# A relational graph network on one core: record rows by DMA, picks two pairs ahead of their sums, and 7, 14 and 15 windows by layer instead of 5, 13 and 15

### Which function is being tuned?

```python
def _rgcn_conv(x, edge_index, edge_type, W, root, bias):
    src, dst = (edge_index[0], edge_index[1])
    x_src = x[src]
    out = x @ root + bias
    for r in range(N_REL):
        mask = (edge_type == r).astype(x.dtype)
        s = jax.ops.segment_sum(x_src * mask[:, None], dst, num_segments=N_NODES)
        c = jax.ops.segment_sum(mask, dst, num_segments=N_NODES)
        out = out + (s / jnp.maximum(c, 1.0)[:, None]) @ W[r]
    return out
# relu after layers 1 and 2; at the end: layernorm(x + out)
```

### Which lines change?

The first layer takes seven windows without gathers (two of them by buckets) and bins them itself, the second fourteen. The record rows are no longer spread by TensorE into PSUM: a new item `K` turns a window's records once on TensorE, VectorE copies them, they are written to DRAM, and each quad of rows is read back by a DMA that repeats it over the partitions (`rowb`). Picks run two pairs ahead of the sums, with three `gs` buffers instead of two, and the keys are made at their own pick.

```diff
-WINDOWS = (5, 13, 15)
+WINDOWS = (7, 14, 15)
@@ schedule: cost
         if it[0] == "T":
-            return 0.3, 0.0, 0.0
+            return 0.0, 0.0, 0.0
+        if it[0] == "K":
+            return 0.1, 0.3, 0.0
@@ schedule: the bucket windows
+        picked = []
+
+        def sums_of(keep):
+
+            while len(picked) > keep:
+                w, k = picked.pop(0)
+                dense.append(("D", w, k))
+                if k == ND - 1:
+                    dense.append(("F", w))
...
                 dense.append(("B", w, k))
-                if k:
-                    dense.append(("D", w, k - 1))
+                picked.append((w, k))
+                sums_of(2)
                 if k == 3:
                     dense.append(("G", w - 1))
-                while nxt and (many - len(nxt)) * (ND - 4) < many * (k + 1):
+                while nxt and k > 1 and (many - len(nxt)) * (ND - 6) < many * (k + 1):
                     dense.append(nxt.pop(0))
-                if k == ND - 3:
+                if k == ND - 5:
                     dense.append(("M", w))
                     if w + 1 in pl.binned[li]:
                         dense.append(("N", w + 1))
-            dense += [("D", w, ND - 1), ("F", w)]
+                if k == ND - 4 and w + 1 in pl.binned[li]:
+                    dense.append(("K", w + 1))
+        sums_of(0)
@@ the DMA queue's engine (SyncE)
+            def rows_in(li, it):
+
+                _, w, k = it
+                n, m = quad_no[li, w, k], len(pl.quads[k])
+                last = [j for j in range(n) if row_place[j] == row_place[n]]
+                if last:
+                    s, count = read[last[-1]]
+                    e.wait_ge(q[s], count)
...
+                e.wait_ge(q["s_rd"], 16 * (w - DN + 1))
+                a = pl.quads[k][0] * P
+                e.dma_start(spread_rows(n)[:, 0:m * P], r_dram[w][a:a + m * P].partition_broadcast(P)).then_inc(spread_landed(n)[0], 16)
...
+                    elif it[0] == "K":
+                        w = it[1]
+                        e.wait_ge(q["s_kc"], w - DN + 1)
+                        e.dma_start(r_dram[w].rearrange("(b p) -> b p", p=P), rect[:]).then_inc(q["s_rd"], 16)
+                    elif it[0] == "T":
+                        rows_in(li, it)
@@ TensorE
-        def pe_spread(e, li, it):
...
-            for j, b in enumerate(pl.quads[k]):
-                o = pl.slot0[w] + b
-                last = e.matmul(tbank(u)[:, j * P:(j + 1) * P], recr[:, o:o + 1].to_broadcast([P, P]), ident16[:],
-                                start=True, stop=True)
-            last.then_inc(q["s_bt"], 1)
+        def pe_turn_records(e, w):
+
+            n, o = pl.NK, pl.slot0[w]
             e.wait_ge(q["s_n1"], w + 1)
+            e.matmul(psB[0:n, 2 * P:3 * P], recr[:, o:o + n], ident16[:], start=True, stop=True).then_inc(q["s_kt"], 1)
@@ ScalarE and VectorE: the one-hots of a quad
-                e.wait_ge(q["s_bt"], n + 1)
+                e.wait_ge(*spread_landed(n))
...
-                    last = e.activation(oT[:, n % 2, b, 0:m * P], tbank(t_of[li, it])[:, 0:m * P], ACT.Abs, bias=dumpc[:, 4 + b:5 + b])
+                    last = e.activation(oT[:, n % 2, b, 0:m * P], spread_rows(n)[:, 0:m * P], ACT.Abs, bias=dumpc[:, 4 + b:5 + b])
@@ ScalarE: the copy of the picked rows
-                        if n > 1:
-                            e.wait_ge(q["s_bdn"], n - 1)
-                        e.activation(gs[:, n % 2, 0:2 * D * m], tbank(t_of[li, it])[:, 0:2 * D * m], ACT.Copy).then_inc(q["s_gv"], 1)
+                        if n > 2:
+                            e.wait_ge(q["s_bdn"], n - 2)
+                        e.activation(gs[:, n % 3, 0:2 * D * m], tbank(t_of[li, it])[:, 0:2 * D * m], ACT.Copy).then_inc(q["s_gv"], 1)
@@ VectorE: keys
                     elif it[0] == "B":
                         _, w, k = it
-                        if k + 1 < ND or w + 1 < pl.W[li]:
-                            keys(duo_no[li, w, k] + 1)
+                        keys(duo_no[li, w, k])
```

More of the change, by code:

```diff
@@ L127, in __init__ @@
         self.SCN = max(n * self.parts[p[0]] for n, p in zip(self.span, self.phases))
-        assert self.W[0] <= self.D
 def odd_rows(n, kind):
@@ L202, in schedule @@
             dense += xs + [("N", 0)]
-        for w in range(pl.D, W):
-            assert li
         for w in range(min(W, pl.D)):
@@ L213, in schedule @@
                     dense.append(("G", w - 1))
-                while nxt and (many - len(nxt)) * (NPC - 6) < many * (k + 1):
+                sooner = 4 if w + 1 == pl.D else 0
+                while nxt and (many - len(nxt)) * (NPC - 6 - sooner) < many * (k + 1):
                     dense.append(nxt.pop(0))
-                if k == NPC - 4:
+                if k == NPC - 4 - sooner:
                     dense.append(("M", w))
@@ L219, in schedule @@
                         dense.append(("N", w + 1))
+                if k == NPC - 7 and sooner and w + 1 in pl.binned[li]:
+                    dense.append(("K", w + 1))
                 if k == NPC - 2 and w + 1 == pl.D and w + 1 < W:
@@ L450, in rgcn_kernel @@
     quad_no, duo_no, made = {}, {}, {}
+    read, row_place = [], []
+    NRB = 3
     nd = na = 0
@@ L469, in rgcn_kernel @@
             elif it[0] == "T":
-                t_of[li, it] = len(t_uses)
                 quad_no[li, it[1], it[2]] = len(quad_no)
@@ L473, in rgcn_kernel @@
                 made[li, it[1], it[2]] = ("s_ot", nd) if by_dve(li, it) else ("s_oa", na)
-                t_uses.append(("s_ot", nd) if by_dve(li, it) else ("s_oz", na))
+                read.append(("s_ot", nd) if by_dve(li, it) else ("s_oz", na))
+                at = NRB if (it[1], it[2]) == (pl.D, 0) else sum(p < NRB for p in row_place) % NRB
+                row_place.append(at)
             elif it[0] == "B":
@@ L545, in rgcn_kernel @@
         small_counts = [w > 0 and pl.win[w][2] <= 2 for w in range(DN)]
+        r_dram = {w: nc.dram_tensor(f"r_dram{w}", [pl.parts[w] * P], F16).ap() for w in range(DN, W)}
         a_dram = [nc.dram_tensor(f"a_dram{w}", [P, NB * KD], U8 if small_counts[w] else F16).ap() for w in range(DN)]
@@ L602, in rgcn_kernel @@
         tmask = sb("tmask", [P, TH, NR], F16)
-        cinvr = sb("cinvr", [P, -(-DN // 3), P])
-        quarter = lambda w: 32 * (w % 3 if w < DN else (w - DN) % 3)
-        assert W - DN <= 3 * NR
+        cinvr = sb("cinvr", [P, -(-pl.W[0] // 3), P])
+        quarter = lambda w: 32 * (w % 3)
+        NCI = 3 * -(-pl.W[0] // 3)
+        assert W - NCI <= 3 * NR
         def weights_of(w):
             a = quarter(w)
-            return cinvr[a:a + NR, w // 3, :] if w < DN else wt[a:a + NR, 0, (w - DN) // 3, :]
+            return cinvr[a:a + NR, w // 3, :] if w < NCI else wt[a:a + NR, 0, (w - NCI) // 3, :]
         cnt = sb("cnt", [NR, P])
@@ L613, in rgcn_kernel @@
         nkey, nwc = sb("nkey", [P, NXT]), sb("nwc", [P, NXT])
+        rect = sb("rect", [pl.NK, P], F16)
+        rowb_first = sb("rowb_first", [P, 4 * P], F16)
         recr, reck = sb("recr", [P, NSL], F16), sb("reck", [P, NSL])
@@ L687, in rgcn_kernel @@
             pass
-        gs = sb("gs", [P, 2, 2 * 2 * D], F32R)
+        gs = sb("gs", [P, 3, 2 * 2 * D], F32R)
         okb = sb("okb", [P, 6, NR * P + 2], F32R)
-        over = 2 * 4 * D + 6 * (NR * P + 2)
+        rowb = sb("rowb", [P, NRB, 4 * P], F16)
+        over = 3 * 4 * D + 6 * (NR * P + 2) + NRB * 2 * P
         if over < AF * PIECE * KD:
@@ L732, in x_row @@
             return ring[:, ring_of[j] * P:(ring_of[j] + 1) * P]
+        spread_rows = lambda n: rowb[:, row_place[n]] if row_place[n] < NRB else rowb_first[:]
+        spread_landed = lambda n: (s_row[row_place[n]], 16 * (1 + row_place[:n].count(row_place[n])))
         tbank = lambda u: (psT + psY)[u % TB]
@@ L740, in rgcn_kernel @@
                  "s_mask s_copy s_rep s_bd s_oh s_dn s_fd s_fp s_wd s_mb s_xa s_cv tSP tPE tACT tDVE tPOOL gd gp s_xw s_n1 "
-                 "s_bt s_ot s_oa s_oz s_bg s_gv s_ok s_bdn s_xi s_xk s_xz s_xo s_xpe s_xe s_xg").split()
+                 "s_kt s_kc s_rd s_ot s_oa s_oz s_bg s_gv s_ok s_bdn s_xi s_xk s_xz s_xo s_xpe s_xe s_xg").split()
         q = {n: sem(n) for n in names}
@@ L751, in rgcn_kernel @@
         s_z = [sem(f"s_z{i}") for i in range(NZ)]
+        s_row = [sem(f"s_row{i}") for i in range(NRB + 1)]
         s_xs = [sem(f"s_xs{i}") for i in range(YS)]
@@ L932, in weights_in @@
                 e.dma_start(slot(n), s_dram[g]).then_inc(s_si[n % NS], 16)
+            def rows_in(li, it):
[5 more added lines that the diff above has]
+                    e.wait_ge(q[s], count)
+                if (w, k) == (DN, 1):
+                    piece = piece_no[li, ("C", DN - 1, NPC - 1)] + 1
+                    e.wait_ge(q["s_dn"], piece)
+                    if DN - 1 in pl.built[li]:
+                        e.wait_ge(q["s_cv"], piece)
+                e.wait_ge(q["s_rd"], 16 * (w - DN + 1))
+                a = pl.quads[k][0] * P
```

(34 more changed lines are left out.)

### What did one profiled run look like?

One profiled execution on the slowest core, in us unless ns is written; L12 is line 12 of the kernel. 1 busy time (PEld: TensorE's weight loads), 2 busy tenths in 40 slices (PEclk: granted clock), 3 DMA queues, 4 the chain that ended last, 5 costly groups with the idle time before them and its releaser, 6 DMA issues.

```text
span 1841.2 us, 30160 instructions
## 1 busy us (share of the span) xinstructions
PE 1615.8 (88%) x8940; PEld 1218.2 (66%) x8940; DVE 1105.2 (60%) x2963; ACT 1165.5 (63%) x2050; POOL 1360.3 (74%) x1378
## 2 busy tenths in 40 slices
PE   7948899998999988679999999989579998899884
PEld 4524665655666666468877877767368888778783
DVE  7988667898987875120146766666020056677753
ACT  3579234765779888288855545444278877787650
POOL 5777577777777777577777777777577777777775
PEclk9979555998999999789999999999899999999985
DMA  8612243544455565596754434345597643433343
GB/s 271 202 46 65 69 96 79 166 142 134 135 148 159 162 177 174 175 295 185 203 147 116 125 107 123 112 129 148 171 293 197 195 115 99 103 98 104 103 113 109
DMA packets 197337, 266.68 MB, mean 145 GB/s; under 512 B 38620, under 2 KB 150368, under 8 KB 197172
## 3 DMA queue, kind: packets, MB, share of 16 engines
q1 hardware_dynamic: 149524, 173.27, 29.1%
q0 software_dynamic: 43840, 89.72, 20.9%
q10 hardware_dynamic: 3808, 1.71, 0.4%
HBM read 183.04 MB, written 81.52 MB: 144 GB/s over the span
## 4 chain that ended last, share of the span: by engine, by line
PE 37%; POOL 27%; DVE 14%; issue 11%; ACT 6%; DMA 3%; DVEq 1%; SPq 1%; POOLq 0%; ACTq 0%
POOL ring L1083 27%; PE psD L1396 6%; PE psB L1396 5%; PE psGR L1314 5%; PE psRB L1314 4%; DVE V L2072 3%; PE psB L1367 2%; PE psD L1464 2%; PE psT L1449 2%; DMA aring<-a_dram 2%; PE psB L1464 2%; PE psB L1368 2%; ACT oT L1599 2%; DVE S L2014 2%; DVE rows L1828 1%
## 5 line engine op out<-in xcount | busy, mean ns | idle before, releaser
L1083 POOL DMA_INDIRECT ring<-ytab,idxc x1274 | 1249.3, 981 | 423.0 <-issue 380.6
L1396 PE MATMUL psD<-afull,xs 128*128 128x488 f32 (+1 forms) x1078 | 337.7, 441 | 36.1 <-DVE xs L2191 16.8
L2153 DVE TENSOR_SCALAR okb<-odd_h,reck 128x429 fp32r<-128x429 f16 (+2 forms) x450 | 286.3, 684 | 117.4 <-PE psD L1464 94.4
L1622 ACT ACTIVATE afull<-aring 128x976 fp32r<-128x976 uint8 (+3 forms) x250 | 232.6, 991 | 52.6 <-PE psD L1396 20.6
L1396 PEld LDWEIGHTS psD<-afull,xs 128*128 128x128 f32 (+1 forms) x1078 | 210.5, 200 | 76.2 <-DVE xs L2191 22.1
L1314 PE MATMUL psGR<-S,ring 128*128 128x68 f32 (+2 forms) x1288 | 187.5, 295 | 31.6 <-DMA ring<-ytab,idxc 25.7
L1314 PEld LDWEIGHTS psGR<-S,ring 128*128 128x128 f32 x1288 | 183.0, 214 | 44.0 <-issue 37.7
L1314 PE MATMUL psRB<-S,ring 128*128 128x68 f32 (+2 forms) x1260 | 177.6, 290 | 26.4 <-DMA ring<-ytab,idxc 24.9
L1314 PEld LDWEIGHTS psRB<-S,ring 128*128 128x128 f32 x1260 | 174.2, 209 | 38.7 <-issue 28.4
L1590 ACT ACTIVATE V<-V,val 128x25 f16<-128x25 f16 (+3 forms) x384 | 116.6, 442 | 116.7 <-DVE V L2048 115.3
L1464 PE MATMUL psD<-okb,gs 128*128 128x428 f32 (+2 forms) x700 | 181.5, 382 | 2.6 <-ACT gs L1660 1.3
(11 more groups left out here) (258 smaller groups left out, 2595.7 us busy)
## 6 DMA issues: line engine op xcount, KB each, us to landing
ytab<-yst SPq DMA_DIRECT2D x144, 256.0 KB
aring<-a_dram SPq DMA_DIRECT2D x96, 244.0 KB
ring<-ytab,idxc POOLq DMA_INDIRECT x1274
S<-s_dram SPq DMA_DIRECT2D x88, 138.0 KB
a_dram<-aring SPq DMA_DIRECT2D x48, 244.0 KB
aring<-a_dram SPq DMA_DIRECT2D x24, 488.0 KB
S<-s_dram SPq DMA_DIRECT2D x66, 174.0 KB
hrows<-yst SPq DMA_DIRECT2D x96, 64.0 KB
```

The source lines that it names most:

```text
L1083: e.indirect_dma_start(rows_at(n, i, m), None, Y[li % 2], bass.IndirectOffsetOnAxis(ap=idxc[0:m, t:t + 1], axis=0)).then_inc(landed(n), 16)
L1396: last = e.matmul(bank[:, 0:KD], xs[0:m, s, i, :], a, start=(i == 0 and s == 0), stop=(i == NB - 1 and s == 1))
L1622: e.activation(afull[:, n % AF, 0:m, :], counts(it[1], cc % AS)[:, o:o + m, :], ACT.Copy).then_inc(q["s_cv"], 1)
L2153: last = e.tensor_scalar(run3(okb[:, n % 3 * 2 + j, 0:NR * c + 1]), keys_of[c], reck[:, at:at + 1], None, ALU.is_equal)
```

### What were the times without the change?

| | us |
|---|---|
| median of 3 executions (lowest, highest) | 1840.48 (1840.01, 1842.74) |
| profiled execution: its own time | 1843.04 |
| profiled execution: its span in the trace | 1841.2 |
| PE / DVE / ACT / POOL busy in the span | 1615.8 / 1105.2 / 1165.5 / 1360.3 |
| chain that ended last: PE / POOL / DVE / issue | 37% / 27% / 14% / 11% |

### What was predicted before the run?

Row gathers on POOL, mostly their issue, were taken to bound the kernel wherever other engines keep up. From 1840 us, 57 us of gathers saved and about 20 us given back made 1803, put at 1804 us, range 1782 to 1843.

### Faster or slower?

New time over old: 1.0242, so slower.

| | before | after |
|---|---|---|
| median, us (lowest, highest; 8 executions each) | 1839.58 (1838.11, 1842.98) | 1884.47 (1878.38, 1891.96) |
| ratio, 95% interval | | 1.0242 [1.0221, 1.0263] |
| span of the profiled execution, us | 1841.2 | 1883.2 |

What follows compares the result with a forecast made beforehand.

Steps and rivals of the forecast that it cites:

- the gathers saved: First layer: gathers begin eight groups (32 tiles) later, 42 us saved; second layer: three groups (12 tiles) later, 15 us.
- wherever the other engines keep up: Row gathers on POOL: the condition under which their count sets the kernel's end.
- slack in the first layer: First layer, PE: part of its 93 of 100 us busy is slack, so only about 20 of 42 us is lost.
- the second layer's 15 us stay: Second layer: 12 tiles fewer at 1.28 us save 15 us, kept because PE is not worse there.
- the third layer: Third layer: keeps its gather count, so shorter spread work on PE buys almost nothing.
- the record rows by DMA: Record spreads leave PE: not worse in the second layer, almost nothing gained in the third; no DMA cost listed.
- The stated way to slower: First layer: PE or DVE becomes the limit, PE's 588 us make 638, kernel about 1883 us; slower 0.14.

### Why was the prediction wrong?

**The main cause.** The first layer's engines had no room for two more windows beside the gathers: its five count windows kept TensorE, ScalarE and VectorE busy until after the last gather, and the two bucket windows, whose buffers lie in the count windows' storage, come only behind them. The count windows ended at 734.3 us before and at 733.0 us after, while the last gather began at 767.0 and 726.0 us, so the two bucket windows and the last rows ran for 87 us after the fifth count window with nothing left to gather, and the second layer's gathers waited 93.1 us instead of 11.4. With half of the dense products, ScalarE's count stores and VectorE's one-hots all cut in the first layer (on a list that has the bucket windows ahead of the last gathers), the fifth count window ended at 650.2 us instead of 716.6, the second layer's gathers began at 756.4 us instead of 819.1 and the kernel took 1825.3 us, 0.9899 of before. From the fifth window's end to the second layer's first gather it still took 106 us.

**Right: the gathers saved.** The forecast took 32 gathers at 1.31 us from the first layer, 42 us; its last gather came 41.0 us earlier. That the count of gathers sets the end only "wherever the other engines keep up" was said, and there they did not.

**Wrong, the step that failed: slack in the first layer.** The forecast added 53 us of TensorE work and some 36 us on VectorE to a layer in which they were 93 and 83 of 100 us busy, argued that part of TensorE's busy time was slack (a dense product at 0.38 us against 0.22 us back to back), and let the layer give back 20 of its 42 us. It gave back 82 us. The added work was sized about right (TensorE and VectorE were each 40 us longer busy in the layer), but ScalarE, 83 of 100 us busy before, got 34 us more and was not in the sum, and the slack did not carry the work. The forecast set all of it against the layer's busy shares, but the bucket windows' part ran only behind the fifth count window, where TensorE was 68 of 87 us busy. Half of the products left out, on the list with the bucket windows ahead, moved the second layer's start by 5.2 us, which the scatter between executions does not tell from nothing. Cutting ScalarE's stores moved it by 9.8 us, VectorE's one-hots by 21.4 us, all three by 62.7 us. The engines hand each block to one another, and when one is relieved the next takes over: with half of the products gone, TensorE's idle time on ScalarE's copies ahead of the others grew from 3.4 to 18.3 us. The Trainium skill says under "Identifying the Most-Contended Engine" in "Perfetto Trace Analysis" that matmul busy time is not a good measure of how close TensorE is to its roofline (the best rate it can reach), while occupancy is a fair one for VectorE and ScalarE. For TensorE these runs agree: with half of the dense products left out its busy time fell by 29 us, a third of the 88 us that 245 products make at 0.36 us each. For the other two it is not shown: cuts of nearly the same size, 78 us of ScalarE's busy time and 80 us of VectorE's, moved the second layer by 9.8 and 21.4 us.

**Not a matter of the list's order.** In the changed kernel's list 21 of the 26 pairs of the first layer's bucket windows stand behind its last gathered group. With the list changed so that all of them stand ahead of it, the wait at the handover fell by 50.5 us and 55.4 us of waits came up within the layer; the second layer still began at 819.1 us.

**Wrong: the second layer's 15 us stay.** Twelve gathers left, but in the list the last pairs and seven late rows stand behind its last gather, and the wait at the second handover grew from 10.7 to 23.4 us. The layer became 3.7 us shorter.

**Wrong in a small term: the third layer.** The forecast put it at nothing. It took 4.9 us longer, and 6.0 us longer with the DMA rows and the longer lead under the old window counts.

**Mis-sized: the record rows by DMA.** The forecast counted the spreads that left TensorE as a small relief and put the DMA in their place at nothing. With the rows spread by TensorE again under the new window counts the kernel took 1869.2 us instead of 1884.5, a third of the loss; with the DMA rows and the longer lead but the old window counts it took 1846.1 us, ratio 1.0040 [1.0027, 1.0052]. While POOL waits after the last gather, the rows' DMA stands in the chain: the chain of waits there holds steps of 3.5, 3.6 and 3.7 us from the issue of a row read to the one-hot that uses it. The Trainium skill, "DMA: Bandwidth & Descriptors", section "Anatomy of one DMA — SWDGE (gpsimd) path", gives a fitted fixed part of about 2.0 us for a DMA issued from GpSimd. The trace times the whole step, and that of reads of 128 KB issued from SyncE, so no run here measures that part.

**The stated way to slower had the number, not the reason.** It took TensorE's 588 us at its share of the layer's time, 58 us more, less 15 us in the second layer, and came to 1883 us; the run took 1884. That is in part luck: the layers changed by +40.7, -3.7 and +4.9 us. And TensorE alone was not the limit, as the 5.2 us show.

**Left open.** How much of the loss is each engine's can't be split further: the single cuts add up to 36.4 us of the joint 62.7. Of the 87 us behind the fifth count window the pairs themselves are the smaller part: with 22 of 26 left out, still 56 us passed between its end and the second layer's first gather. Nor is it shown what the bucket windows would cost if they did not share storage with the count windows and could run beside them.

### What carries over to other kernels?

When work moves from an engine that sets the pace onto others, look in that very stage at all of them at once: three engines at 80 to 93 of 100 us busy, handing blocks to one another, were full here, and relieving one of them gave back 5 to 21 us where relieving all three gave 63. What doesn't fit beside the pacing engine comes after it, and then counts at its full serial length (87 us here, against 41 us of gathers saved). A good first question is whether the stage's other milestones, here the ends of the windows, would move at all when the pacing engine gets less to do. A second is whether the new work may start at all before the old work has left its buffers.

### What did the runs show of the hardware?

Fewer matmuls did not make TensorE proportionally less busy: with 245 dense products left out its busy time from 300 to 796 us fell from 456 to 427 us, 0.12 us for each product, and the granted clock was lower in the same stretch (0.93 against 1.00 of full speed between 620 and 717 us; 1.00 is the upper of the clock's two levels, 2.4 GHz, and a mean below it has part of the stretch at 1.2 GHz). In the stretch behind the fifth count window of the changed kernel, where TensorE was 68 of 87 us busy, its granted clock was 0.82 on average, against 1.00 from 600 to 700 us, where it was 97 of 100 us busy; before the change, the end of the layer (733 to 779 us) had 0.81 as well. Over whole executions, the record rows by DMA under the old window counts went with a mean clock of 0.888 to 0.899 in six executions, against 0.901 to 0.910 in nine of the kernel before; what part of the 0.4% the clock has is not shown.
